# Scores of the third and fourth head pair in halves between the decays, and expert 3's operands in buffers of their own

**Profile.** The page is one execution under the profiler, slowest core; times in us unless marked ns, Lnnn a source line. Parts: engine busy times, 40 slices in busy tenths (PEclk is TensorE's granted clock), DMA queues, the critical chain, the costliest instruction groups (busy, mean ns, idle before and its releaser), DMA issues.

```text
span 673.0 us, 14632 instructions
## 1 busy us (share of the span) xinstructions
PE 497.2 (74%) x5848; PEld 340.6 (51%) x5848; DVE 541.8 (81%) x1412; ACT 327.5 (49%) x572; POOL 395.8 (59%) x601
## 2 busy tenths in 40 slices
PE   4789696499577997799675499664099867079668
PEld 3676485376333665557432278332058524068428
DVE  6757548526389997399999998999999999999443
ACT  5134511697374754575564336665033666115460
POOL 1733001410058788318895988889988889998100
PEclk9788658598597978799576599687589977679788
DMA  9400000000620037331701000100100000000003
GB/s 196 162 0 1 1 0 1 0 1 3 113 78 0 2 63 191 56 72 66 128 1 63 1 0 1 65 1 1 63 1 0 2 1 2 0 1 0 3 2 121
DMA packets 41284, 24.72 MB, mean 37 GB/s; under 512 B 33664, under 2 KB 39168, under 8 KB 40192
## 3 DMA queue, kind: packets, MB, share of 16 engines
q1 hardware_dynamic: 41216, 23.78, 14.5%
HBM read 13.36 MB, written 10.42 MB: 35 GB/s over the span
## 4 chain that ended last, share of the span: by engine, by line
DVE 42%; PE 37%; ACT 8%; POOL 7%; issue 3%; DMA 2%; SPq 1%; DVEq 0%; POOLq 0%; ACTq 0%
DVE psum L1278 7%; DVE arena L1273 7%; PE psum L515 6%; PE psum L568 5%; DVE arena L1266 5%; DVE psum L1275 5%; PE psum L623 4%; PE psum L527 4%; PE psum L533 3%; PE psum L391 3%; POOL arena L951 2%; POOL arena L949 2%; PE psum L458 2%; DVE psum L1247 2%; PE psum L505 1%
## 5 line engine op out<-in xcount | busy, mean ns | idle before, releaser
L951 POOL TENSOR_TENSOR arena<-arena 128x30 f32<-128x30 f32 (+14 forms) x240 | 127.1, 530 | 18.8
L949 POOL TENSOR_TENSOR arena<-arena 128x30 f32<-128x30 f32 (+14 forms) x240 | 118.7, 494 | 18.3
L1278 DVE TENSOR_TENSOR psum<-psum,arena 128x336 f32<-128x336 f32 (+27 forms) x232 | 109.0, 470 | 0.0
L1273 DVE TENSOR_TENSOR arena<-psum,arena 128x336 f32<-128x336 f32 (+27 forms) x232 | 107.1, 461 | 0.0
L1275 DVE TENSOR_TENSOR psum<-psum,arena 128x162 f32<-128x162 f32 (+13 forms) x240 | 86.8, 362 | 0.3
L1266 DVE TENSOR_TENSOR arena<-psum,arena 128x162 f32<-128x162 f32 (+13 forms) x240 | 84.7, 353 | 1.7
L568 PE MATMUL psum<-keep,arena 128*128 128x512 f32 x128 | 72.7, 732 | 16.0 <-ACT arena L811 16.0
L934 POOL TENSOR_TENSOR arena<-arena 128x512 f32<-128x512 f32 x16 | 30.5, 1904 | 86.9 <-ACT arena L820 72.5
L515 PE MATMUL psum<-hnT,keep 128*128 128x512 f32 x128 | 62.9, 640 | 4.1 <-ACT s L776 4.1
L623 PEld LDWEIGHTS psum<-keep,gbuf 128*128 128x128 f32 x248 | 58.2, 310 | 14.9 <-DVE gbuf L1338 6.0
L623 PE MATMUL psum<-keep,gbuf 128*128 128x128 f32 x248 | 56.0, 377 | 5.1 <-DVE gbuf L1338 5.1
(11 more groups left out here) (217 smaller groups left out, 1026.2 us busy)
## 6 DMA issues: line engine op xcount, KB each, us to landing
scratch<-s SPq DMA_DIRECT2D x32, 256.0 KB, 5.3
arena<-scratch SPq DMA_DIRECT2D x7, 1024.0 KB, 4.8
keep<-in_late_dram SPq DMA_DIRECT2D x1, 2309.0 KB, 9.0
arena<-in_xT_dram SPq DMA_DIRECT2D x3, 672.0 KB
out_dram<-h SPq DMA_DIRECT2D x7, 256.0 KB, 2.0
arena<-in_early_dram SPq DMA_DIRECT2D x1, 880.0 KB, 5.0
arena<-in_xT_dram SPq DMA_DIRECT2D x1, 588.0 KB
out_dram<-h SPq DMA_DIRECT2D x1, 192.0 KB, 1.9
```

What stands on the lines that cost most here:

```text
L949: tt(p, ar(C30 + 32 * r + r + 1, (0, r), (1, m)), ar(A30 + r + 1, (32, r), (0, m)), ALU.mult).then_inc(mul3, 1)
L951: tt(o, o, p, ALU.subtract).then_inc(sub3, 1)
L1273: tt(plow, column, ar(a0 + fold(0, r), (S, 3), (32, cut), (0, m)), ALU.mult).then_inc(low_mul, 1)
L1278: tt(low, low, plow, ALU.subtract).then_inc(low_sub, 1)
```

**Starting point.**

- median of 3 runs: 671.26 us (670.49 to 680.43)
- profiled execution, its own time: 675.2 us
- its span: 673.0 us
- VectorE busy: 541.8 us (81%)
- TensorE matmul busy: 497.2 us (74%)
- GpSimd busy: 395.8 us (59%)
- ScalarE busy: 327.5 us (49%)
- chain that ended last: DVE 42%, PE 37%, ACT 8%, POOL 7%, issue 3%, DMA 2%

**Reference program.**

```python
q = _l2norm(_silu(h @ Wq)); k = _l2norm(_silu(h @ Wk)); v = _silu(h @ Wv)
beta_e = beta[None] * m[..., None]          # m: which expert a token is routed to
g_e = jnp.where(m[..., None], g[None], 0.0)
def step(S, x):                             # per token; S has an entry for each expert, sequence and head
    qt, kt, vt, bt, gt = x
    S = S * jnp.exp(gt)[..., None, None]
    kv = jnp.einsum('bhk,ebhkv->ebhv', kt, S)
    delta = (vt[None] - kv) * bt[..., None]
    S = S + kt[None, :, :, :, None] * delta[..., None, :]
    return (S, jnp.einsum('bhk,ebhkv->ebhv', qt * scale, S))
_, o = jax.lax.scan(step, S0, xs)
core = jnp.einsum('ble,eblhv->blhv', w_full, o)
gate = _silu((h @ Wg).reshape(Bs, Ls, H, DV))
core = core * jax.lax.rsqrt(jnp.mean(core * core, axis=-1, keepdims=True) + 1e-05)
return (core * o_norm_weight * gate).reshape(Bs, Ls, VDIM) @ Wo
```

**Patch.** The scores of the third pair are split: half of them ahead of the decays of head 2, half behind. The scores of the fourth pair move behind the second half of the first core, ahead of the decays of head 4, with their other half behind the gates of the second pair. A30 is there twice; C30 is there twice too, and lies in the 16 unused rows of the folded scores. So the load of a head's scores waits for the `add` of two heads before, no longer for its products, and the products of expert 3 no longer wait for `add`. For heads after 1 the norms and logs are taken at later steps of the solve (22 and 19 for 25 and 21), and the gating at step 18 for 28 in odd heads. The same order of jobs is written on TensorE, ScalarE and in the list of phases; that of TensorE stands for all three.

```diff
-        U0, C30, A30 = room(1024), room(1024), room(1024)
+        U0 = room(1024)
+        A30 = [room(1024) for n in range(2)]
+        C30 = [k + 1024 for k in KQS0]
...
                 if n >= 2:
-                    sp.wait_ge(c_made, n - 1)
-                    sp.wait_ge(c3_made, n - 1)
+                    sp.wait_ge(added, n - 1)
                 sp.wait_ge(s1_out[hh], 64 * (c + 1))
...
             scores_in(4)
+            scores_in(5)
             scores_out(3)
-            scores_in(5)
...
-            def scores(c):
-                done = project_qk(c, 0)
-                for g in range(4):
+            def scores(c, part=None):
+                a, z = (0, 4) if part is None else (2 * part, 2 * part + 2)
+                done = project_qk(c, a)
+                for g in range(a, z):
                     ready = done
-                    if g < 3:
+                    if g + 1 < z:
                         done = project_qk(c, g + 1)
                     score(c, g, ready)
...
             scores(1)
-            scores(2)
+            scores(2, 0)
             decays(2)
-            scores(3)
+            scores(2, 1)
             for c in range(1, NC):
                 core(c - 1, 0)
                 decays(2 * c + 1)
                 core(c - 1, 1)
+                if c == 1:
+                    scores(3, 0)
                 if c + 1 < NC:
                     decays(2 * c + 2)
                 project(c - 1)
                 values(c)
                 gates(c)
+                if c == 1:
+                    scores(3, 1)
...
-                for made, decayed, scored in ((A30, A0[n % 2] + 3 * S, KQS0[n % 2]), (C30, EC0 + 3 * S, KQS0[n % 2] + 32)):
-                    if n and made == C30:
-                        pool.wait_ge(added, n)
+                for made, decayed, scored in ((A30[n % 2], A0[n % 2] + 3 * S, KQS0[n % 2]), (C30[n % 2], EC0 + 3 * S, KQS0[n % 2] + 32)):
                     tt(ar(made, (32, 16), (1, 32)), ar(decayed, (32, 16), (1, 32)), ar(scored, (64, 16), (1, 32)), ALU.mult)
                     last = tt(ar(made + 991, (-33, 15), (1, 15)), ar(decayed, (32, 15), (1, 15)),
-                              ar(scored + 1951, (-65, 15), (1, 15)), ALU.mult)
+                              ar(scored, (64, 15), (1, 15)), ALU.mult)
...
-                    if n >= 2 and r == (28 if n % 2 else 6):
+                    if n >= 2 and r == (18 if n % 2 else 6):
                         gate(n // 2 - 1, n % 2)
...
-                    if n + 1 < H and r == (17 if n == 1 else 25):
+                    if n + 1 < H and r == (25 if n == 0 else 17 if n == 1 else 22):
                         take(n + 1)
-                    if n + 1 < H and r == (14 if n == 1 else 21):
+                    if n + 1 < H and r == (21 if n == 0 else 14 if n == 1 else 19):
                         logs(n + 1)
```

More of the change, by code:

```diff
@@ L70, in phases @@
     yield from ((("values", 0), len(FIRST)), (("scores", 0), 24), (("decays", 0), 8), (("gates", 0), 8),
-                (("decays", 1), 8), (("scores", 1), 24), (("scores", 2), 24), (("decays", 2), 8), (("scores", 3), 24))
+                (("decays", 1), 8), (("scores", 1), 24), (("scores", 2, 0), 12), (("decays", 2), 8), (("scores", 2), 12))
     for c in range(1, NC):
         yield from ((("core", c - 1, 0), 8), (("decays", 2 * c + 1), 8), (("core", c - 1, 1), 8))
+        if c == 1:
+            yield ("scores", 3, 0), 12
         if c + 1 < NC:
@@ L76, in phases @@
         yield from ((("project", c - 1), 8), (("values", c), 8), (("gates", c), 8))
+        if c == 1:
+            yield ("scores", 3), 12
 def phase_ends():
@@ L777, in score, with scores @@
                   ACT.Copy).then_inc(bank_free, 2)
[L779 to L782, removed]
+            def scores(c, part=None):
+                a, z = (0, 4) if part is None else (2 * part, 2 * part + 2)
+                project_qk(c, a)
+                for g in range(a, z):
+                    if g + 1 < z:
                         project_qk(c, g + 1)
@@ L943, in solve @@
                     p = ar(P30, (m, r), (1, m))
-                    o = ar(C30 + r + 1, (32, r), (1, m))
+                    o = ar(C30[n % 2] + r + 1, (32, r), (1, m))
                     if k:
@@ L948, in solve @@
                         pool.wait_ge(c3_made, n + 1)
-                    tt(p, ar(C30 + 32 * r + r + 1, (0, r), (1, m)), ar(A30 + r + 1, (32, r), (0, m)), ALU.mult).then_inc(mul3, 1)
+                    tt(p, ar(C30[n % 2] + 32 * r + r + 1, (0, r), (1, m)), ar(A30[n % 2] + r + 1, (32, r), (0, m)), ALU.mult).then_inc(mul3, 1)
                     pool.wait_ge(mul3, 30 * n + k + 1)
                     tt(o, o, p, ALU.subtract).then_inc(sub3, 1)
-                    if n >= 2 and r == (28 if n % 2 else 6):
+                    if n >= 2 and r == (18 if n % 2 else 6):
                         gate(n // 2 - 1, n % 2)
@@ L1302, in add @@
                     dve.wait_ge(ct_done, n)
-                tt(UD, ar(RF0 + 1, (32, 16), (1, T)), ar(C30 + 1, (32, 16), (1, T)), ALU.add)
-                tt(UO, ar(RF0, (32, 15), (1, 15)), ar(C30 + 991, (-33, 15), (1, 15)), ALU.add).then_inc(added, 1)
+                tt(UD, ar(RF0 + 1, (32, 16), (1, T)), ar(C30[n % 2] + 1, (32, 16), (1, T)), ALU.add)
+                tt(UO, ar(RF0, (32, 15), (1, 15)), ar(C30[n % 2] + 991, (-33, 15), (1, 15)), ALU.add).then_inc(added, 1)
             def unfold(n):
```

**Effect.** Run time went up by 0.96%.

The change made the kernel slower by about 1%: a median of 681.5 us over 20 runs (676.15 to 686.21) against 674.07 us (669.86 to 680.43, 20 runs) for the kernel before. The ratio is 1.0096, with a 95% interval of 1.0066 to 1.0126, so 6.5 us; the two medians as they stand differ by 7.4 us. The profiled execution has a span of 676.9 us, against 673.0 us before.

A forecast was written before the change was run, and what follows sets the result against it. The prediction took VectorE to bound the kernel from 187 to 627 us. Gains of 10.7 + 0.7 + 4.6 + 1 = 17.0 us, less about 1.5 us for new waits, gave 671.3 - 15.5 = 655.8 us, range 649.5 to 664 us.

The forecast's parts named there:

- the frame of the sum: From 187 to 627 us VectorE bounds the kernel, solving head after head; the change can win the gaps, 17.0 us.
- the wait in head 1: In head 1 `logs` waits 10.7 us for the logarithm of head 2's norms; the whole wait goes.
- the second such wait: VectorE's second wait for a logarithm, of the norms of head 3: 0.7 us, expected to go.
- the 4.6 us that VectorE waits for GpSimd: GpSimd, held up waiting for `add`, ends late twice; VectorE's 4.6 us of waiting counted as gone.
- 1 us for `make_c`: `make_c` slows beside GpSimd's products after head 0; with them moved, 1 us in all comes back.
- 17.0 us of gains in the sum: VectorE's expected gains: 10.7 + 0.7 + 4.6 + 1 us, before the allowance for new small waits.
- The 1.5 us for new small waits: Allowance for new small waits anywhere in the changed kernel: about 1.5 us taken off the gains.
- I expect them to fit, since a head lasts 53 us: The fourth pair's scores, 27.6 us, nearly 14 us a half, fit in a stretch of cores and decays alone.
- The rival of the prediction: Both halves delay decays of heads 4 and 5; VectorE idles most of 27.6 us: about 683 us, chance 0.03 (over 2% slower).

**Why the prediction was wrong.**

The prediction was 655.8 us, with 649.5 to 664 us as the range: 15.5 us below the 671.3 us of three runs. The kernel took 681.5 us, where the kernel before took 674.07 us over 20 runs; by the ratio it is 6.5 us slower.

**The step that failed** was the frame of the sum: "From 187 to 627 us the kernel is bound by VectorE", so that what goes from VectorE's waits goes from the time. It left out that the last core (TensorE's product for the fourth pair of heads, which reads VectorE's last solve) waits for a second chain: the last gating on GpSimd, behind it the projection of the third pair, the values and the gates of the fourth pair on TensorE, 35.1 us in one row. In the kernel before that chain ended only 1.1 us ahead of VectorE's. Had it stayed where it was in time, VectorE's gains beyond about 1 us would have been worth nothing; only a gating that moves forward with VectorE lets them through.

**The main cause of the slowdown** is the line that the prediction passed over: the gating in odd heads went from step 28 of the solve to step 18. Steps count down from 30, so step 28 is the third and step 18 comes ten steps later. From the start of head 7's products on GpSimd to its last gating it was 10.4 us before and 21.9 us after, 11.4 us more, while the products themselves started only 4.8 us earlier. So the gating came 6.6 us later in all, and the last core 6.1 us. With the gating of head 7 alone put to step 24 in the changed kernel, the time fell from 681.5 to 672.86 us. With it put to step 18 alone in the kernel before, the time rose from 674.8 to 691.06 us over 4 runs; the profile puts about 12 us of this down to the ten steps. The last core began 9.7 us after VectorE was ready in the changed kernel, and 0.05 us after in the kernel before.

**The gains in heads 1 to 3 came in full.** The prediction gave 10.7 us for the wait in head 1; head 1 went from 66.7 to 55.8 us. It gave 0.7 us for the second such wait, and head 2 went from 53.8 to 52.4 us. It took the 4.6 us that VectorE waits for GpSimd as gone, and gave them to the second buffers; 0.8 us are left, but with the order of the scores alone, and one buffer, 1.3 us were left. In the kernel before GpSimd had stood 6.4 us in head 3, waiting for inverse norms, ahead of the 2.9 us that VectorE then waited for it. It gave 1 us for `make_c`, which fell from 2.83 us to about 2, while `make_a` went up from 1.75 to about 2 (2.82 us in head 5): 3.2 us less for the two over all heads. Against 17.0 us of gains in the sum, heads 1, 2, 3, 6 and 7 gave 18.2 us.

**The 1.5 us for new small waits were the term that was mis-sized:** it measured 14.3 us (11.1 us in head 4, 3.2 us in head 5, where the gating now runs beside `logs`) and 0.4 us in head 0. This came with the order of the scores: with that alone heads 4 and 5 were 9.0 and 3.1 us longer. "I expect them to fit, since a head lasts 53 us" was argued from the room in a head and not from the fixed order on TensorE and ScalarE. The last half of the fourth pair's scores kept TensorE from 412.9 to 428.0 us, ahead of the core that GpSimd's gating and the norms of head 5 were waiting behind. VectorE waited 9.5 us for the logarithm and GpSimd 20.9 us for the inverse norms. With that half moved behind the decays of head 5, head 4 came down from 64.1 to 53.6 us and the kernel to 675.92 us, but head 5 went to 60.0 us, as the scores were then stored late. With this move and the gating at step 24 together, 671.09 us.

So the miss adds up. Between the forecast of 15.5 us less and the 6.1 us more of the profiles are 21.6 us: 13.2 us of stalls beyond the 1.5 us allowed for, 9.6 us of the last core waiting behind VectorE, less 1.2 us of gains that were larger than forecast.

The chain of waits of the changed kernel, from 412 to 456 us (start and length in us), shows how the half of the scores (L520, L532, L538) leads to the gating (L973, L977) over the second pair's core (L585, L591) and its inverse norms:

```profile
412.93 6.87 PE psum L520 x16
419.80 1.68 PE psum L532 x16
...
426.07 1.96 PE psum L538 x128
428.06 1.00 ACT s L784
429.39 2.88 PE psum L585 x169
...
437.26 5.17 PE psum L591 x8
443.18 1.92 ACT rs L845
445.16 4.95 POOL gbuf L973 x4
450.18 4.97 POOL gbuf L977 x4
```

This stall is also why GpSimd, which no longer had to wait for `add`, reached head 7 only 4.8 us earlier; with the half of the scores moved behind the decays of head 5 it got there 12.8 us earlier than in the kernel before. **The rival of the prediction**, that both halves push decays of heads 4 and 5 back, named the right place for one of the two halves but the wrong price (683 us by standing still for 27.6 us): only the later half shows as a stall. That 683 us lies near the measured 681.5 us is chance: counted from the first `make_a`, VectorE was done 3.5 us earlier than before, and the time was lost behind it. The range had no room for any slowdown at all.

**What the parts are worth:** the new order of the scores alone, with nothing else of the change, took 669.44 us against 676.09 us for the kernel before in the same comparison (ratio 0.9922, 0.9871 to 0.9972). The second buffers of expert 3's operands, with the new wait of the loads and the later norms and `logs`, but the old order of the scores, took 694.05 us (1.0344); there the load of head 3 holds up the store of the third pair's scores behind it, and VectorE waits 16.6 us for a logarithm. With both, the changed kernel, and its last gating at step 24, the kernel took 672.86 us (0.9962, 0.9917 to 1.0008), no gain over the order alone that these runs can show. What the buffers add to the new order, apart from that gating, is therefore not resolved; nor is the move of the gatings in heads 3 and 5 tried by itself.

**What to carry to other kernels.**

Before counting the waits of the engine that is busiest, look at the join where its stage ends and ask what else ends there, and by how much it is ahead: here the second chain had 1.1 us of room, so a gain on VectorE counted only if that chain moved forward too. A job that an engine does "in between" for somebody else (here the gating on GpSimd) is placed by when its consumer needs it; counted in steps of a loop it looks like a detail, but ten steps put the gating 11.4 us later behind its head's products. Where engines and queues work in a fixed order, a job that is moved to fill a hole has to be checked against what stands right behind it in every one of those orders, the load and store queue too.

**What the runs showed of the hardware that was not expected.**

Contention between VectorE and GpSimd moved and did not go away. The products of expert 3 (128x512, L947) took 1.28 us on average for 1.90 us before, as they no longer meet `make_a` and `make_c`; but the small solve steps then met them. In head 7 of the changed kernel GpSimd's step on 108 elements took 1.76 us, in the stretch where `make_a` ran for 1.90 us, and the next 1.80 us, beside `make_c` of 1.92 us; the step after these, on 130 elements, took 0.45 us. Busy time of GpSimd over the kernel was 395.8 us before and 397.1 us after.

The other way round, the `logs` that VectorE makes during head 5 met the gating that now ran beside them. VectorE in the changed kernel, during GpSimd's gating from 481.77 us on:

```profile
484.34 1.28 DVE L1243 TENSOR_TENSOR arena<-gg,mk 128x124 f32<-128x124 f32 x1
485.54 1.34 DVE L1244 TENSOR_TENSOR arena<-mb,lc 128x124 f32<-128x124 f32 x1
486.81 0.21 DVE L1245 TENSOR_SCALAR arena<-nin 128x124 f32<-128x124 f32 x1
486.94 1.34 DVE L1246 SCALAR_TENSOR_TENSOR arena<-nin,lw 128x124 f32<-128x124 f32 x1
```

The same work during head 4, while GpSimd stood still:

```profile
430.97 0.29 DVE L1243 TENSOR_TENSOR arena<-gg,mk 128x124 f32<-128x124 f32 x1
431.18 0.28 DVE L1244 TENSOR_TENSOR arena<-mb,lc 128x124 f32<-128x124 f32 x1
431.37 0.22 DVE L1245 TENSOR_SCALAR arena<-nin 128x124 f32<-128x124 f32 x1
431.50 0.28 DVE L1246 SCALAR_TENSOR_TENSOR arena<-nin,lw 128x124 f32<-128x124 f32 x1
```

Each of the three with two inputs lost about 1 us, and one gating instruction takes about 1.25 us (4.98 us for 4); the one with a single input lost nothing. With the first instruction of `logs` (0.98 us for 0.19) that is 3.9 us in a head that lasted 3.2 us longer than before. The later step of the gating isn't what brings them together: with the order of the scores alone and the gating at step 28, GpSimd waited for the inverse norms until 476.24 us, and two of these rows took 1.28 and 1.34 us as well. The Trainium skill, "SBUF — State Buffer", section "SBUF: two separate sides", says that VectorE with two SBUF inputs and GpSimd take turns at a shared pair of ports, where "the other fully blocks" for the whole instruction of the first; these rows agree with it, in both directions.
